# Expert stage of a vision tower: hidden tile kept in PSUM, third chunk 386 wide, raw weights scaled by GpSimd

**Profiler page.** The page is one execution under the profiler, slowest core; times in us unless marked ns, Lnnn a source line. Parts: engine busy times, 40 slices in busy tenths (PEclk is TensorE's granted clock), DMA queues, the critical chain, the costliest instruction groups (busy, mean ns, idle before and its releaser), DMA issues. The chain is left out here.

```text
span 2833.1 us, 52941 instructions
## 1 busy us (share of the span) xinstructions
PE 2348.1 (83%) x15478; PEld 1515.8 (54%) x15478; DVE 2002.5 (71%) x3197; ACT 1471.9 (52%) x2410; POOL 1337.8 (47%) x994
## 2 busy tenths in 40 slices
PE   4889889889889874788998898899886388988886
PEld 2445556556556553444555565565555255555554
DVE  4873876876876863794578768777776377777776
ACT  3454555555656552355455565565554255555553
POOL 0341744744754663143347546546646244444442
PEclk9999999999999996998999999999998699999998
DMA  3000000000010013200000100100102423232320
GB/s 87 23 30 1 8 16 16 15 30 15 15 30 15 15 31 83 67 23 16 8 1 16 30 15 15 30 15 15 30 22 56 109 83 85 80 87 70 82 79 19
DMA packets 89508, 104.76 MB, mean 37 GB/s; under 512 B 30797, under 2 KB 66902, under 8 KB 89388
## 3 DMA queue, kind: packets, MB, share of 16 engines
q1 hardware_dynamic: 73836, 72.81, 9.1%
q0 software_dynamic: 13376, 30.34, 3.9%
q10 hardware_dynamic: 2176, 0.01, 0.0%
HBM read 62.28 MB, written 45.21 MB: 38 GB/s over the span
## 5 line engine op out<-in xcount | busy, mean ns | idle before, releaser
L929 POOL TENSOR_TENSOR arena<-arena 128x512 f32 (+1 forms) x512 | 798.5, 1595 | 172.4 <-ACT arena L1001 162.1
L667 PE MATMUL ps<-arena 128*128 (+5 forms) x2112 | 730.8, 346 | 68.4 <-DVE arena L1526 40.3
L668 PE MATMUL ps<-arena 128*128 (+5 forms) x2112 | 728.5, 345 | 0.0
L669 PE MATMUL ps<-arena 128*128 (+5 forms) x2112 | 726.9, 344 | 0.0
L1108 PE MATMUL ps<-arena 128*128 (+1 forms) x2048 | 576.7, 282 | 178.5 <-DVE arena L1012 177.0
L1012 DVE SCALAR_TENSOR_TENSOR arena<-arena 128x512 f16<-128x512 f16 (+1 forms) x512 | 477.1, 934 | 319.7 <-ACT arena L968 220.5
L1017 DVE TENSOR_TENSOR arena<-arena 128x512 f32<-128x512 f32 x512 | 535.0, 1045 | 62.3 <-ACT arena L976 53.1
L1109 PE MATMUL ps<-arena 128*128 (+1 forms) x2048 | 576.6, 282 | 0.0
L1110 PE MATMUL ps<-arena 128*128 (+1 forms) x2048 | 575.9, 281 | 0.0
L976 ACT ACTIVATE arena<-ps 128x512 f32 (+1 forms) x512 | 302.8, 591 | 404.4 <-DVE arena L1012 303.9
L968 ACT ACTIVATE arena<-arena 128x512 f16 (+1 forms) x512 | 322.6, 630 | 193.1 <-PE ps L1110 106.1
(11 more groups left out here) (231 smaller groups left out, 2523.5 us busy)
## 6 DMA issues: line engine op xcount, KB each, us to landing
arena<-in_L_ffn_w SPq DMA_DIRECT2D x18, 1024.0 KB, 11.4
token_rows<-arena SPq DMA_DIRECT2D x16, 1026.0 KB
arena<-in_xT SPq DMA_DIRECT2D x18, 512.0 KB, 4.6
residual_rows<-arena SPq DMA_DIRECT2D x16, 512.0 KB, 2.9
arena<-residual_rows SPq DMA_DIRECT2D x16, 512.0 KB, 4.4
out_tokens<-arena SPq DMA_DIRECT2D x16, 512.0 KB
arena<-token_rows,arena POOLq DMA_INDIRECT x88, 4.0
out_tokens<-arena POOLq DMA_INDIRECT x88, 2.6
```

The costliest lines, as they stand in the source:

```text
L667: nc.tensor.matmul(out, x_hi, y_hi, start=start and i == 0, stop=False)
L668: nc.tensor.matmul(out, x_hi, y_lo, start=False, stop=False)
L669: last = nc.tensor.matmul(out, x_lo, y_hi, start=False, stop=stop and i == len(parts) - 1)
L929: pool.tensor_tensor(x, x, g.m[:], ALU.subtract).then_inc(s.sub, 1)
```

**Timings so far.**

- median of 3 runs: 2834.77 us (2833.23 to 2836.54)
- span of the profiled execution: 2833.1 us
- PE busy, whole span: 2348.1 us (83%)
- DVE busy: 2002.5 us (71%)
- ACT busy: 1471.9 us (52%)
- POOL busy: 1337.8 us (47%)
- L1526 (DVE, low half of the hidden tile), 192 of them: 162.9 us, mean 848 ns
- L1526 at 385 columns, 64 of them: mean 1298 ns
- L1526 at 384 columns, 64 of them: mean 558 ns
- expert stage, from 2247 us on: 192 hidden tiles

**Computes.**

```
T = B * L                                  # 2 * 4097 tokens of D = 256
C = ceil(1.25 * T / E)                     # E = 8 experts, hidden F = 1024
buf  = zeros((E, C, D)).at[idx, pos_safe].set(x, mode='drop')
hmid = relu(einsum('ecd,edf->ecf', buf, w1) + b1[:, None, :])
ybuf = einsum('ecf,efd->ecd', hmid, w2) + b2[:, None, :]
y_tok = ybuf[idx, pos_g] * (prb * kept)[:, None]
```

**Modification.** The third chunk is computed 386 columns wide where the hidden tile is concerned (385 + 1; the rows that are put out stay 385). ScalarE writes the relu back into the PSUM bank and makes the high half from there; VectorE makes the low half from the bank. TensorE takes a bank again once the low half is made. The float32 hidden buffer in SBUF goes. The raw weights are scaled in place by GpSimd, whole tensors at a time, behind the gather of the middle chunk and ahead of the first low half; ScalarE waits for that before it makes the high halves, and its drains there go.

```diff
--- before.py
+++ after.py
@@ -1179,6 +1179,7 @@
 NG = len(GROUPS)
 PAIR = 2
 TILES = tuple(-(-w // P) for _, w in GROUPS)
+COLUMNS = tuple(w + w % 2 for _, w in GROUPS)
 PG = PAIR * NG
 ROUNDS = E // PAIR
 
@@ -1300,6 +1301,10 @@
     def width(i):
         return GROUPS[i % NG][1]
 
+    def columns(i):
+
+        return COLUMNS[i % NG]
+
     def tiles(i):
         return TILES[i % NG]
 
@@ -1376,6 +1381,13 @@
                                                                                           axis=0),
                                             in_=g.res[:, i % 2, t], in_offset=None, bounds_check=T - 1,
                                             oob_is_err=False).then_inc(s.put[i % 2], 16)
+
+            def times(q, half, which):
+                pool.wait_ge(s.w_sc, q + 1)
+                settle(g, pool)
+                raw = (g.w1_raw, g.w2_raw)[which]
+                pool.tensor_scalar(raw[:], raw[:], g.f_sc[:, half, which:which + 1], None, ALU.mult)\
+                    .then_inc(s.w_times, 1)
 
             def low(q, half, which):
                 pool.wait_ge(s.w_high, q * 2 + which + 1)
@@ -1400,6 +1412,8 @@
                     if later(ep, i, 2):
                         gather(*later(ep, i, 2))
                     if prepare:
+                        times(q, 1 - half, 0)
+                        times(q, 1 - half, 1)
                         low(q, 1 - half, 0)
                     scatter(*before)
                     if prepare:
@@ -1422,21 +1436,20 @@
                     .then_inc(s.x_high, 1)
 
             def group(ep, i):
-                w, half = width(i), i // NG
+                w, half = columns(i), i // NG
                 for f in range(FC):
                     n = count(ep, i) * FC + f
-                    bank, k = (i * FC + f) % 3, (i * FC + f) % 3
+                    k = (i * FC + f) % 3
                     if f in (4, 6) and later(ep, i, 1):
                         high(*later(ep, i, 1), f // 2 - 2)
 
                     act.wait_ge(s.l1, n + 1)
-                    wait(act, s.h_low, n - 2)
-                    nc.scalar.activation(g.hf[:, k, 0:w], ps[:, 4 + bank, 0:w], ACT.Relu,
+                    nc.scalar.activation(ps[:, 4 + k, 0:w], ps[:, 4 + k, 0:w], ACT.Relu,
                                          scale=g.f_in[:, half], bias=g.b1[:, half, f:f + 1])
-                    act.drain().then_inc(s.relu, 1)
+                    act.drain()
 
                     wait(act, s.l2, n - 2)
-                    nc.scalar.activation(g.hh[:, k, 0:w], g.hf[:, k, 0:w], ACT.Copy).then_inc(s.h_high, 1)
+                    nc.scalar.activation(g.hh[:, k, 0:w], ps[:, 4 + k, 0:w], ACT.Copy).then_inc(s.h_high, 1)
                     q = prepared(ep, i)
 
                     step = (i % NG - 1) * FC + f - 4
@@ -1445,16 +1458,11 @@
                         raw, hi = ((g.w1_raw, g.w1_hi), (g.w2_raw, g.w2_hi))[which]
                         chunks = (DC, FC)[which] // 2
                         at = slice(part * chunks, (part + 1) * chunks)
-                        if step % 4 < 2:
-                            act.wait_ge(s.w_sc, q + 1)
-                            nc.scalar.activation(raw[:, at], raw[:, at], ACT.Copy,
-                                                 scale=g.f_sc[:, 1 - half, which:which + 1])
-                        else:
-                            if part == 0:
-                                act.drain()
-                            nc.scalar.activation(hi[:, 1 - half, at], raw[:, at], ACT.Copy)
+                        if step % 4 >= 2:
+                            act.wait_ge(s.w_times, q * 2 + which + 1)
+                            last = nc.scalar.activation(hi[:, 1 - half, at], raw[:, at], ACT.Copy)
                         if step % 4 == 3:
-                            act.drain().then_inc(s.w_high, 1)
+                            last.then_inc(s.w_high, 1)
 
             for c in range(DC):
                 high(0, 0, c)
@@ -1523,7 +1531,7 @@
                         low(*later(ep, i, 1), f // 2 - 2)
 
                     dve.wait_ge(s.h_high, n + 1)
-                    v.tensor_tensor(g.hl[:, k, 0:w], g.hf[:, k, 0:w], g.hh[:, k, 0:w], ALU.subtract)\
+                    v.tensor_tensor(g.hl[:, k, 0:w], ps[:, 4 + k, 0:w], g.hh[:, k, 0:w], ALU.subtract)\
                         .then_inc(s.h_low, 1)
                     if f == 1 and started:
                         collect(*before)
@@ -1560,13 +1568,13 @@
                 last.then_inc(s.turned, 1)
 
             def hidden(ep, i, f):
-                half, w, n = i // NG, width(i), count(ep, i) * FC + f
+                half, w, n = i // NG, columns(i), count(ep, i) * FC + f
                 if f == 0:
                     pe.wait_ge(s.x_low, (count(ep, i) + 1) * DC)
                     if i % NG == 0:
 
                         wait(pe, s.w_low, (ep * PAIR + half) * 2)
-                wait(pe, s.relu, n - 2)
+                wait(pe, s.h_low, n - 2)
                 k, cols = (i * FC + f) % 3, slice(f * P, (f + 1) * P)
                 products(nc, ps[:, 4 + k, 0:w], [(g.w1_hi[:, half, c, cols], g.w1_lo[:, half, c, cols],
                                                   g.x_hi[:, i % 2, c, 0:w], g.x_lo[:, i % 2, c, 0:w])
@@ -1734,7 +1742,6 @@
     g.tok = mixture.take([P, 3, SUB, ROW], F32)
     g.x_hi = mixture.take([P, 2, DC, QB], F16)
     g.x_lo = mixture.take([P, 2, DC, QB], F16)
-    g.hf = mixture.take([P, 3, QB], F32)
     g.hh = mixture.take([P, 3, QB], F16)
     g.hl = mixture.take([P, 3, QB], F16)
     g.y = mixture.take([P, SUB, D], F32)
@@ -1784,9 +1791,9 @@
         tokenizer(nc, g, a, b, s)
         attention(nc, g, a, b, s)
     f = Names()
-    (f.f_w, f.w_max, f.w_red, f.w_sc, f.w_high, f.w_low, f.turned, f.x_high, f.x_low, f.l1, f.relu, f.h_high,
+    (f.f_w, f.w_max, f.w_red, f.w_sc, f.w_high, f.w_low, f.turned, f.x_high, f.x_low, f.l1, f.w_times, f.h_high,
      f.h_low, f.l2, f.y_made, f.y_done) = semaphores(
-        nc, "f_w w_max w_red w_sc w_high w_low turned x_high x_low l1 relu h_high h_low l2 y_made y_done")
+        nc, "f_w w_max w_red w_sc w_high w_low turned x_high x_low l1 w_times h_high h_low l2 y_made y_done")
     f.ids = semaphores(nc, "ids0 ids1 ids2 ids3 ids4 ids5")
     f.got, f.put = semaphores(nc, "got0 got1 got2"), semaphores(nc, "put0 put1")
     first_expert(nc, g, a, f)
```

**After the run.** The kernel now needs 3.3% more time.

The changed kernel took 2928.16 us (median of 4 runs, 2924.12 to 2933.87) against 2835.43 us before in the same runs: a ratio of 1.0326, 95% interval 1.0311 to 1.0341. It is slower by 93 us. The profiled execution has a span of 2922.4 us, 89.3 us above the one before.

The account below looks back on a forecast made before the run. The prediction took TensorE to set the pace in the expert stage, fed by ScalarE and VectorE. It summed 2834.8 + 119 (ScalarE's waits) - 55 (collision) + 10 (clock, other VectorE passes) to about 2908 us, range 2870 to 2938.

Parts of the forecast that it names:

- The wait: Middle chunk, seventh tile: ScalarE waits for GpSimd's scale pass, released about 17 us late, for seven experts: 119 us lost.
- The gap: GpSimd's 7.04 us with no visible releaser after the gather should now stand ahead of the scale pass.
- The collision: VectorE's subtract, 3.70 us beside a GpSimd pass when fed from SBUF alone, should no longer be held reading PSUM.
- About 55 of the 58 us come back: Expert stage: gain expected from TensorE's waits, 40.3 us for VectorE's subtract and 17.7 us for GpSimd's L1384.
- TensorE sets the pace in the stage: Expert stage: TensorE bounds the time; ScalarE and VectorE feed it each hidden tile, PSUM letting it run two tiles ahead.
- loss and clock: Expert stage: 119 us for ScalarE's waits, about 10 us for lower clock and other VectorE passes beside a busier GpSimd.
- The other side: Gap sits earlier, scaled weights are ready, ScalarE never waits; the 58 us stand alone, near 2780 us; faster: chance 0.08.

**Why the prediction was right in its direction, and where its sum failed.**

The main cause of the loss is that ScalarE, which makes every tile of the hidden layer for TensorE, had to wait for GpSimd's scale pass in the middle of a chunk. In the changed kernel it waited so seven times, 134.6 us in all. The kernel before with this move alone took 2961.85 us, 4.3% more, and the changed kernel with the scaling back on ScalarE took 2858.3 us, 0.7% more than before.

**The wait (right, its size short).** The prediction said that the pass would stand behind the gather and a gap of 7 us in GpSimd's order, and would hold ScalarE for 17 us seven times, 119 us. It was 19.2 us seven times. The mis-sized term is the pass, put at 3 to 4 us because it has one input; it took 5.44 us, longer than GpSimd's subtract with two inputs and a float16 result (4.15 us mean in the same trace). Why it takes longer was not tested. With 5.4 us behind 2441.7, where GpSimd's first ordinary operation began in the trace before, the forecast's own sum has 2427.9 to 2447.1, 19.2 us.

**The gap (right).** It stood ahead of the scale pass. A tiny GpSimd operation right behind the all-reduce drew it into time in which GpSimd idled anyway; the changed kernel then took 2878.28 us, 50 us less. By the trace before, a gap stands ahead of the first ordinary operation behind an all-reduce over partitions each time (7.0 to 7.8 us, seven times), and another ahead of the all-reduce (5.9 to 7.1 us, six times; the seventh lies in a longer wait). The Trainium skill, GPSIMD Engine Reference, section 2.1 Instruction dispatch, puts "approximately 6 µs" on the first call to a freshly loaded GpSimd kernel, with no visible instruction; the trace agrees with 5.9 us at the least ahead of the all-reduce and shows somewhat more, 7.0 to 7.8 us, on the way back.

**The collision (mechanism right).** VectorE's subtract, held up to 4.6 us before, was never over 0.7 us once it read PSUM, and 386 columns alone changed nothing (ratio 0.9997, 0.9987 to 1.0006). The Trainium skill, SBUF — State Buffer, section Who interferes with whom, says that a VectorE instruction with two SBUF inputs contends with a GpSimd instruction that reads SBUF, and that one with at most one does not, outside its two-port modes. The traces agree for the subtract: 0.56 us beside a GpSimd pass with an input in PSUM, and 3.3 to 4.6 us with both inputs in SBUF.

**What the collision was worth (wrong).** The step that failed is "About 55 of the 58 us come back". The 58 us were TensorE's waits in the kernel before, 40.3 us for the subtract and 17.7 us for GpSimd's low half, and the forecast took both for the collision. Followed stop by stop, only 16.6 us stood behind a subtract held beside GpSimd. Another 23.7 us stood behind VectorE's largest values of the next weights and its wait for the all-reduce, which come ahead of a subtract in VectorE's order. With relu in PSUM, 386 columns and the scaling left on ScalarE, nothing came back: 2858.3 us against 2838.8 us. TensorE's stops behind a held instruction did fall from 16.6 to 1.9 us; the collision had passed to a stage of VectorE's finishing work that reads SBUF alone (2.8 to 3.9 us instead of 1.2), and that cost TensorE next to nothing.

What took the gain is a serial chain through GpSimd in every expert: gather, scatter, switch, all-reduce, scales, then gather, switch, low half, scatter, low half, next expert. The time that TensorE gained beside it, it waited at its end: from 9.2 to 31.5 us behind the all-reduce, and from 17.7 to 40.4 us for the low half. The longer stops were followed by a lower granted clock (0.92 against 0.96 over the stage), and the same matmuls took 498.1 us and not 490.0. The sentence that TensorE sets the pace in the stage left this chain out.

What shows the chain is the tiny operation that takes 7 us out of it. With relu in PSUM it brought 58 us (2858.3 to 2800.06). In the kernel before it brought none (2849.21 against 2838.35 us): the low halves, started earlier, held other instructions that VectorE feeds from SBUF, and TensorE stood behind held instructions for 37.8 us instead of 16.6.

So the 58 us are no sum of two gains. The same PSUM part cost 0.7% by itself, gave back about 1% (30 us) with the scaling on GpSimd, and was worth 1.8% with the gap out of the chain. In the forecast's sum, loss and clock were put at 119 + 10 = 129 us and the gain at 55 us, 74 us in all. Measured, the moved scaling alone cost 123 us and the rest gave 30 us back, 93 us in all. The 135 us of ScalarE's waits are thus 123 us of time, so that the low 119 us came out near it; the gain, 25 us too large, is most of the 20 us by which the forecast was short.

**The other side.** The rival was that scaled weights would be ready in time and only the 58 us stand alone, near 2780 us. They were never ready in time, and the part left alone did not give the 58 us either.

**What to carry to other kernels.**

Before work is moved to an engine that is less busy, look where its order puts it: what stands ahead of it there, who waits for its result, and what that one feeds. GpSimd at 47% was the worse place, since the pass fell behind a gather and a switch and held the engine that feeds TensorE. Waits that the trace shows for two engines in one round don't add up to a gain, and a list of waits names only the instruction that came last: look at what stood ahead of it in its engine's order. Follow a whole round, see which chain closes it, and take time out of that chain first.

**What the runs showed of the hardware that was not expected.**

A mix of an all-reduce over partitions and ordinary operations on GpSimd costs a gap each way, 5.9 to 7.1 us ahead of the all-reduce and 7.0 to 7.8 us behind it in the kernel before, without an instruction that is counted as busy; the indirect gathers in between did not draw it, the next ordinary operation in program order did, and one of 0.26 us can draw it forward. GpSimd's one-input float32 pass over 2048 elements a partition took 5.44 us, its two-input pass with a float16 result 4.15 us. ScalarE's relu took 642 ns into PSUM and 666 ns into SBUF at 384 columns, the high-half copy 491 ns from PSUM and 523 ns from SBUF. A VectorE operation with one SBUF tensor as input was held beside a GpSimd pass as well: four TENSOR_SCALAR of 256 columns took 5.5 us together where they take 1.1 us, seven times in the kernel before with the tiny operation; in which mode they ran no run shows.
